# Gated cross-attention block with quantised FFN: the FFN tiles of a step go out of PSUM by ScalarE and into the residual by GpSimd

## What was changed

In the 14 steps `add_ffn` on VectorE is replaced by two operations: ScalarE copies each FFN tile, scaled, from PSUM to `y` in SBUF (`scaled_ffn`), and GpSimd adds `y` to the residual. FFN tiles 0 and 1 now go to the two banks of `ps_tr`, tiles 2 and 3 to those of `ps_proj`. The order on TensorE at the end of a step was FFN 0, PV 0, FFN 1, PV 1, FFN 2, PV 2, transpose 0, FFN 3, PV 3, transpose 1; it becomes FFN 0, FFN 1, PV 0, PV 1, transpose 0, FFN 2, PV 2, transpose 1, FFN 3, PV 3. GpSimd makes its four additions between those of the FFN bias and those of the output bias. The epilogue keeps `add_ffn` on VectorE. The new waits keep the shared banks and `y` from being overwritten.

```diff
@@ -213,9 +213,12 @@
             sem(n) for n in ("nmean2_done", "sq2_done", "ve2_done", "rstd2_done", "a2_done", "ln2_done"))
         y_ready, yq_ready = sem("y_ready"), sem("yq_ready")
         y_rounded, yqT_ready = sem("y_rounded"), [sem("yqT_ready0"), sem("yqT_ready1")]
-        x1_biased, ffn_done, out_ready = sem("x1_biased"), sem("ffn_done"), sem("out_ready")
+        x1_biased, ffn_done, ffn_scaled, out_ready = (sem(n) for n in ("x1_biased", "ffn_done", "ffn_scaled", "out_ready"))
 
         block = ctx.enter_context(nc.Block())
+
+        def ffn_bank(g, t):
+            return (ps_tr if has(g + 2) and t < 2 else ps_proj)[:, t % 2, :]
 
         def kv_bank(n):
             return ps_score[:, 1 - n % C // 2, n % 2 * 512:(n % 2 + 1) * 512]
@@ -471,6 +474,8 @@
                     pe.wait_ge(maxT_ready, s + 1)
                     if has(s - 1):
                         pe.wait_ge(y_rounded, T * s)
+                        if has(s + 1):
+                            pe.wait_ge(ffn_scaled, T * (s - 1) + t + 1)
                 pe.wait_ge(att_ready, T * s + t + 1)
                 for c in range(C):
                     last = pe.transpose(ps_tr[:, t % 2, c * P:(c + 1) * P], att[:, t, c * P:(c + 1) * P], ident[:, :])
@@ -479,7 +484,8 @@
             def project_out(g, s, t):
                 if t >= 2:
                     pe.wait_ge(x1_ready, T * g + t - 1)
-
+                elif has(g - 1) and has(g + 1):
+                    pe.wait_ge(ffn_scaled, T * (g - 1) + t + 3)
                 pe.wait_ge(attT_ready, T * g + t + 1)
                 ts = slice(t * P, (t + 1) * P)
                 for k in range(C):
@@ -489,15 +495,18 @@
                 last.then_inc(wo_done, 1)
 
             def feed_forward(g, s, t):
-                if t >= 2:
+                if has(s + 1):
+                    if t < 2:
+                        pe.wait_ge(y_rounded, T * (g + 1))
+                    else:
+                        pe.wait_ge(qT_ready, C * (s + 1) + t + 1)
+                elif t >= 2:
                     pe.wait_ge(out_ready, T * g + t - 1)
-                elif has(s + 1):
-                    pe.wait_ge(qT_ready, C * (s + 1) + t + 3)
                 else:
                     pe.wait_ge(x1_ready, T * g + t + 3)
                 pe.wait_ge(yqT_ready[t // 2], 16 * (g + 1))
                 for k in range(C):
-                    last = pe.matmul(ps_proj[:, t % 2, :], yqT[:, t, k, :], wt_T[:, k, :],
+                    last = pe.matmul(ffn_bank(g, t), yqT[:, t, k, :], wt_T[:, k, :],
                                      start=k == 0, stop=k == C - 1)
                 last.then_inc(ffn_done, 1)
 
@@ -525,13 +534,16 @@
                     score(s, bank, 2 * n + 1)
                     project_q(s + 1, s, 1 - slot, n + 1)
                 project_q(s + 1, s, 1 - slot, C - 1)
-                for t in range(T):
-                    if has(s - 1):
-                        feed_forward(s - 1, s, t)
-                    if has(s):
-                        apply_v(s, b, bank, t)
-                    if has(s) and t >= 2:
-                        transpose_att(s, t - 2)
+                feed_forward(s - 1, s, 0)
+                feed_forward(s - 1, s, 1)
+                apply_v(s, b, bank, 0)
+                apply_v(s, b, bank, 1)
+                transpose_att(s, 0)
+                feed_forward(s - 1, s, 2)
+                apply_v(s, b, bank, 2)
+                transpose_att(s, 1)
+                feed_forward(s - 1, s, 3)
+                apply_v(s, b, bank, 3)
 
 
             pe.wait_ge(masks_ready, 2)
@@ -696,6 +708,8 @@
 
             def deviation2(g, slot, t):
                 act.wait_ge(nmean2_done, T * g + t + 1)
+                if has(g - 1) and has(g + 1):
+                    act.wait_ge(out_ready, T * (g - 1) + t + 1)
                 nc.scalar.activation(y[:, t, :], res[:, slot, t, :], ACT.Square, bias=nmean2[:, t:t + 1],
                                      accum_out=sq2[:, t:t + 1]).then_inc(sq2_done, 1)
 
@@ -709,6 +723,10 @@
                     act.wait_ge(attT_ready, T * (g + 1))
                 nc.scalar.activation(ps_tr[:, 1 - t % 2, :], res[:, slot, t, :], ACT.Identity, scale=a2[:, t:t + 1],
                                      bias=nb2[:, t:t + 1]).then_inc(y_ready, 1)
+
+            def scaled_ffn(g, t):
+                act.wait_ge(ffn_done, T * g + t + 1)
+                copy(y[:, t, :], ffn_bank(g, t), consts[:, 3:4]).then_inc(ffn_scaled, 1)
 
             def high_attT(s, t):
                 act.wait_ge(att_transposed, T * s + t + 1)
@@ -746,8 +764,12 @@
                 probabilities(s, 3)
                 high_qT(s + 1, 2)
                 high_qT(s + 1, 3)
-                for t in range(2):
-                    high_attT(s, t)
+                scaled_ffn(s - 1, 0)
+                scaled_ffn(s - 1, 1)
+                high_attT(s, 0)
+                scaled_ffn(s - 1, 2)
+                high_attT(s, 1)
+                scaled_ffn(s - 1, 3)
 
             def high_kv(n):
                 act.wait_ge(kv_projected, n + 1)
@@ -976,13 +998,14 @@
                 low_qT(s + 1, 2)
                 low_p_last(s)
                 low_qT(s + 1, 3)
-                for t in range(T):
-                    add_ffn(s - 1, 1 - slot, t)
-                    if t == 1 and has(s + 3):
-                        shift1(s + 3, 1 - slot)
-                    divide(s, t)
-                    if t >= 2:
-                        low_attT(s, t - 2)
+                divide(s, 0)
+                divide(s, 1)
+                if has(s + 3):
+                    shift1(s + 3, 1 - slot)
+                low_attT(s, 0)
+                divide(s, 2)
+                low_attT(s, 1)
+                divide(s, 3)
 
             def low_kv(n):
                 dve.wait_ge(kv_hi_ready, n + 1)
@@ -1156,6 +1179,11 @@
                     pool.wait_ge(res_loaded[slot], 16 * (b + 1))
                 gp.tensor_tensor(res[:, slot, t, :], res[:, slot, t, :], bo_b[:, :], ALU.add).then_inc(res_biased, 1)
 
+            def add_ffn(g, slot, t):
+                pool.wait_ge(x1_biased, T * g + t + 1)
+                pool.wait_ge(ffn_scaled, T * g + t + 1)
+                gp.tensor_tensor(res[:, slot, t, :], res[:, slot, t, :], y[:, t, :], ALU.add).then_inc(out_ready, 1)
+
             def bias_x1(g, slot, t):
                 pool.wait_ge(y_ready, T * g + t + 1)
                 gp.tensor_tensor(res[:, slot, t, :], res[:, slot, t, :], bias_b[:, :], ALU.add).then_inc(x1_biased, 1)
@@ -1179,6 +1207,8 @@
                 pool.wait_ge(p_last_ready, s + 1)
                 for t in range(T):
                     bias_x1(s - 1, 1 - slot, t)
+                for t in range(T):
+                    add_ffn(s - 1, 1 - slot, t)
                 for t in range(T):
                     bias_x(s, b, slot, t)
```

## What the kernel has to compute

```python
# x (8, 1024, 512), ctx (8, 64, 256), 16 heads of 32; all float32
h   = layernorm(x)
q   = h @ Wq + bq;  k = ctx @ Wk + bk;  v = ctx @ Wv + bv
att = softmax(q k^T / sqrt(32)) @ v                   # per head
x1  = x + tanh(g_xattn) * (att @ Wo + bo)
n   = layernorm(x1)
n_q = clip(round(n / s), -127, 127) * s               # s = max(act_scale, 1e-5)
out = x1 + tanh(g_ffn) * (n_q @ (ternary_weight - 1).T + bias)
```

## The kernel as it stood

| what | value |
|---|---|
| median of 3 runs | 665.53 us (663.15 to 665.7) |
| the profiled execution | 666.51 us, span 664.7 us |
| PE busy | 588.5 us (89%) |
| VectorE (DVE) busy | 500.9 us (75%) |
| ScalarE (ACT) busy | 399.0 us (60%) |
| GpSimd (POOL) busy | 416.1 us (63%) |
| mean granted TensorE clock | 0.97 of full speed |

### One profiled run, no edit

The page is one execution under the profiler, slowest core; times in us unless marked ns, Lnnn a source line. Parts: engine busy times, 40 slices in busy tenths (PEclk is TensorE's granted clock), DMA queues, the critical chain, the costliest instruction groups (busy, mean ns, idle before and its releaser), DMA issues.

```text
span 664.7 us, 12255 instructions
## 1 busy us (share of the span) xinstructions
PE 588.5 (89%) x4471; PEld 315.1 (47%) x4500; DVE 500.9 (75%) x1086; ACT 399.0 (60%) x614; POOL 416.1 (63%) x339
## 2 busy tenths in 40 slices
PE   2395899999999999999999999999999999999494
PEld 1143364545455554645454554546454545545251
DVE  4575677878878787878788787878787786768464
ACT  2665658474756668584747576685847475462740
POOL 7432456849394866768493948667684939183663
PEclk9797999999999999999999999999999999999797
DMA  8959874777758577767577577967676665443004
GB/s 294 232 129 212 171 205 100 220 132 182 206 128 249 117 223 146 244 106 216 138 184 204 129 223 152 232 127 243 108 215 139 185 145 127 136 114 141 17 17 158
DMA packets 170875, 110.40 MB, mean 166 GB/s; under 512 B 136000, under 2 KB 162112, under 8 KB 164928
## 3 DMA queue, kind: packets, MB, share of 16 engines
q1 hardware_dynamic: 170816, 109.62, 64.8%
HBM read 38.80 MB, written 16.78 MB: 84 GB/s over the span
## 4 chain that ended last, share of the span: by engine, by line
PE 34%; DVE 24%; ACT 21%; issue 10%; POOL 5%; SPq 3%; DMA 3%; DVEq 0%; POOLq 0%; ACTq 0%
PE ps_proj L391 21%; ACT pT_hi L694 8%; ACT p L692 7%; DVE res L923 4%; PE ps_score L423 4%; DVE res L887 3%; DVE pT_lo L864 3%; DVE nmax L881 3%; ACT qT_hi L675 3%; PE ps_tr L476 3%; POOL res L1161 2%; SPq L264 2%; PE ps_proj L500 2%; DVE qT_lo L876 2%; DVE a L908 2%
## 5 line engine op out<-in xcount | busy, mean ns | idle before, releaser
L391 PE MATMUL ps_proj<-xnT,wq_hi 128*128 128x512 f16 x512 | 153.5, 382 | 13.3 <-DMA xnT<-xn_hilo 13.0
L1150 POOL TENSOR_TENSOR pT_lo<-p,pT_hi 128x1024 f16<-128x1024 f32 x48 | 101.6, 2130 | 38.1 <-ACT pT_hi L694 38.0
L656 ACT ACTIVATE attT_hi<-ps_tr 128x512 f16<-128x512 f32 x64 | 38.0, 597 | 135.8 <-PE ps_tr L476 135.8
L1139 POOL TENSOR_TENSOR xn_hilo<-xn,xn_hilo 128x512 f16<-128x512 f32 x64 | 73.9, 1163 | 47.3 <-ACT xn_hilo L656 47.3
L391 PE MATMUL ps_proj<-wo_hi,attT_hi 128*128 128x512 f16 x256 | 97.2, 380 | 5.1 <-DVE attT_lo L939 5.1
L1135 POOL TENSOR_TENSOR rstd<-ve,half 128x2 f32<-128x2 f32 x32 | 22.5, 703 | 120.5 <-DVE ve L898 120.5
L391 PE MATMUL ps_proj<-xnT,wq_lo 128*128 128x512 f16 x256 | 97.5, 381 | 0.0
L391 PE MATMUL ps_proj<-wo_lo,attT_hi 128*128 128x512 f16 x256 | 97.0, 379 | 0.0
L391 PE MATMUL ps_proj<-wo_hi,attT_lo 128*128 128x512 f16 x256 | 97.0, 379 | 0.0
L1161 POOL TENSOR_TENSOR res<-res,bias_b 128x512 f32<-128x512 f32 x64 | 79.5, 1276 | 10.9 <-DVE pT_lo L864 10.9
L391 PEld LDWEIGHTS ps_proj<-xnT,wq_hi 128*128 128x128 f16 x512 | 48.8, 98 | 72.9 <-issue 14.8
(11 more groups left out here) (99 smaller groups left out, 1234.1 us busy)
## 6 DMA issues: line engine op xcount, KB each, us to landing
res<-in_x SPq DMA_DIRECT2D x16, 1024.0 KB, 6.0
x_in<-in_x SPq DMA_DIRECT2D x15, 1024.0 KB, 6.9
out_x<-res SPq DMA_DIRECT2D x15, 1024.0 KB, 4.8
q_hilo<-qT_hi SPq DMA_DIRECT2D x64, 128.0 KB, 2.4
q_hilo<-qT_lo SPq DMA_DIRECT2D x64, 128.0 KB, 2.4
q_max<-qT_hi SPq DMA_DIRECT2D x64, 128.0 KB, 2.4
x_in<-in_x SPq DMA_DIRECT2D x2, 512.0 KB, 4.9
y<-in_L_xattn_Wq SPq DMA_DIRECT2D x1, 1024.0 KB, 7.9
```

Of the source, the lines that this page charges most:

```text
L391: last = pe.matmul(dst, lhsT, rhs, start=k0 and n == 0, stop=k1 and n == len(pairs) - 1)
L1139: gp.tensor_tensor(xn_hilo[:, t, 1, :], xn[:, t % 2, :], xn_hilo[:, t, 0, :], ALU.subtract).then_inc(xn_split, 1)
L1150: gp.tensor_tensor(pT_lo[:, 2 * c:2 * c + 2, :].rearrange("p a n -> p (a n)"), p32[:, c % 2, :], pT_hi[:, 2 * c:2 * c + 2, :].rearrange("p ...
```

## Measured

About level: a run takes 0.48% more time than it did.

| what | before | after |
|---|---|---|
| median | 665.62 us (4 runs, 663.15 to 665.99) | 669.22 us (4 runs, 668.7 to 670.34) |
| ratio, 95% interval | | 1.0048 (1.0033 to 1.0063) |
| span of the profiled execution | 664.7 us | 666.9 us |
| PE busy | 588.5 us (89%) | 595.2 us (89%) |
| VectorE busy | 500.9 us (75%) | 471.2 us (71%) |

The kernel is slower by 3.6 us. The work moved as written: VectorE lost about 30 us, ScalarE gained 38 us and GpSimd 69 us, each addition costing more on GpSimd (1.24 us) than it had on VectorE (0.75 us).

The account below looks back on a forecast made before the run. GpSimd's four added additions were to delay the row maxima, for which TensorE waits: 0.25 us a step (about 0.2 plus 0.05) times 14 steps is 3.5 us, so 665.5 + 3.5 = 669 us, range 658 to 678.

Parts of the forecast that it names:

- The path on which their delay was to reach the scores: End of a step: GpSimd's four additions delay the output bias, first attention addition and row maxima; about 0.2 us remains.
- TensorE's gain at the end of the step: End of a step: TensorE begins the next output projection about 1.0 us earlier, then loses it waiting for the row maxima.
- The first attention addition of a step: On VectorE: it starts 1.1 us later, now behind GpSimd's output bias of tile 0 instead of the projection.
- How much of that VectorE absorbs: VectorE's idle time before its next attention additions absorbs 0.92 us of the 1.1 us delay, leaving about 0.2 us.
- The first norm's later work: GpSimd's later first-norm work holds ScalarE's normalisation up by about 3 us; allowed 0.05 us a step.
- The two wrong terms: Per step: about 0.2 us left of the first attention addition's delay, and 0.05 us for the later first-norm work.
- The way to the other side: VectorE absorbs all the delay; 1.0 us saved in each of 14 steps gives about 651.5 us; faster by over 0.5%: 0.27.

## Afterwards

### Why the prediction was right, and where its account was not

The kernel was forecast at 669 us, slower by 3.5, and came out at 669.22 against 665.62, slower by 3.6. The direction, the size and the culprit (GpSimd's four additions) were right. The path on which their delay was to reach the scores was not, and the size came out right by luck: two errors cancelled.

- **The main cause of the measured outcome is the four additions on GpSimd**, which make its later low halves of the first norm late, so that two small VectorE operations are held by them for 0.32 us more in each step. The kernel before with four spare additions of 128x512 on GpSimd between the FFN bias and the output bias, and nothing else of the change, took 670.39 us, a ratio of 1.005 against the change's 1.0048, and a step of 36.93 us against 36.94. Before it was 36.61.
- **TensorE's gain at the end of the step.** It was put at 1.0 us, worth nothing because TensorE would wait for the row maxima later. The output projection began 0.80 us earlier (6.38 instead of 7.18 us after GpSimd's FFN bias begins), and TensorE's wait for the spread row maxima grew from 2.2 to 13.6 us over 13 steps, 0.9 us a step. Right in kind and nearly in size.
- **The first attention addition of a step**, VectorE's sum of projection and residual. It was to start 1.1 us later, behind GpSimd; it started 1.13 us later. Right.
- **How much of that VectorE absorbs.** This step failed. By its idle time 0.92 us was to be absorbed and 0.2 us to remain. The reserve was 1.10 us and 0.03 us remained: the third attention addition starts 17.46 us after the FFN bias before and 17.49 after. The idle times were right as read, but VectorE's instructions start 0.08 to 0.09 us before the one ahead ends when they wait for nothing, and that comes on top at each of the two idle times. With two of GpSimd's bias additions moved behind the first two of the first norm's low halves the first attention addition stayed 1.1 us late, and the kernel took 665.39 us, a step of 36.60, as before the change. The delay cost nothing, but only just: with the four additions on VectorE instead the first attention addition came 0.56 us later still, and the step grew by 0.56 us over the kernel before.
- **The first norm's later work.** This term failed too, and it carried the loss. It was allowed 0.05 us a step, and measured about 0.32, nearly all of the 0.33. The chain is this: GpSimd makes the first norm's first two low halves (the float16 remainders of its output) 4.9 us later; ScalarE, which needs one to be done before it reuses its buffer, waits 39.2 us in all instead of 3.4, so the third low half comes 3.0 us later; and two small VectorE operations of the second norm, the variances `ve` and the scales `a` of two tiles, fall against GpSimd's third and fourth low halves and last until those end (0.36 instead of 0.16 us, 1.02 instead of 0.90), all on the way to the row maxima, for which the scores wait.
- **The two wrong terms cancelled, which was luck**: 0.2 us of the first attention addition's delay and 0.05 of the first norm's forecast, 0.03 and 0.32 measured. Fourteen steps at 0.25 us gave 3.5 us; twelve full intervals at 0.33 us gave 4.0, and in the two traces the stretches ahead of these intervals and behind them were 1.7 us shorter after. The traced executions differ by 2.2 us and the medians by 3.6: the trace before is of one of the longer of its kernel's executions (666.51 us), the trace after of the fastest of its kernel (668.7 us).
- **The way to the other side**, 651.5 us if the 1.0 us of TensorE were kept, needed a clear path to the row maxima. Part of it was shown to be there: with GpSimd's fourth low half held until `a` was made the changed kernel took 659.55 us, 1.1% under the kernel before. Most of that gain is hardly the change's own: `a` fell from 1.02 to 0.21 us, and in the kernel before it took 0.90 us too. How much the kernel before would gain by the same wait was not tried.

That VectorE's small operation really waits for GpSimd, and doesn't merely end at the same time, rests on that last run: the only edit was the wait on GpSimd, and `a` went from 1.02 to 0.21 us. The Trainium skill, page "SBUF — State Buffer", section "SBUF: two separate sides", states that VectorE and GpSimd share a pair of SBUF ports as "an **exclusive lock**, not a bandwidth split", held for a whole instruction by the one that starts first; on VectorE's side this holds for operations in a two-port mode or with two SBUF inputs. The trace agrees: `a` started after GpSimd's low half and ended 0.02 us after it in the kernels before and after. That `a` ran in a two-port mode is not shown by the trace.

### What to carry to other kernels

Moving work to an engine that shows idle time is not free even when its own lateness is absorbed: follow what comes behind the new work on that engine to the next operation that somebody on the critical chain waits for. Look for tiny operations that last as long as a large one of another engine and end with it; one wait that lets the tiny one go first was worth 0.83 us a step here. And do not rest a term on one stretch of idle time: count the points of a step from one fixed event, before and after, and see at which point the difference appears.

### What the runs showed of the hardware that was not expected

- A VectorE `tensor_scalar` of two columns (`a`) takes 0.21 us when GpSimd is still, and up to 1.02 us when a 128x512 GpSimd operation is under way; it ends 0.02 us after that one. Not every small operation is held: `nmean`, a `tensor_scalar` of one column, took 0.15 to 0.16 us all 64 times in the trace after, also in the middle of GpSimd's output bias (at 314.08 us). Nor is the `tensor_reduce` out of PSUM, which took 1.21 us beside that output bias (at 314.15 us) and 1.22 before the change with GpSimd still (at 313.86 us).
- A 128x512 float32 addition with both inputs in SBUF took VectorE 1.28 to 1.52 us while GpSimd made its own, and GpSimd's went from 4.96 / 4 = 1.24 to 6.34 / 4 = 1.59 us. They took turns: VectorE's addition begun at 309.11 ended at 310.50, 0.55 us after GpSimd's last FFN bias addition (309.95), and the next GpSimd addition, begun at 309.90, ended at 311.63, 1.13 us after VectorE's. Out of PSUM, with one input in SBUF, VectorE takes 0.75 us beside GpSimd and does not slow it. The Trainium skill, page "SBUF — State Buffer", section "SBUF: two separate sides", names a VectorE operation "with two SBUF inputs" as one that takes the shared pair against a GpSimd operation that reads SBUF, and the trace agrees with it. So an FFN tile copied to SBUF first was no cheaper to add on VectorE while GpSimd worked: it cost about twice as much.
